# Four range maxima of VectorE moved from the steps into the loading stage of a recurrent kernel

## The chip, the cores and the metric

The kernel runs on all 8 cores of one Trainium2 chip. The metric is the device time in microseconds (us) of one execution, which is that of the slowest core. The engines are named as in the profile: PE is TensorE (matmuls; PEld its weight loads), DVE is VectorE, ACT is ScalarE, POOL is GpSimd, SP is SyncE, whose queue issues nearly all DMAs.

## The reference

A gated recurrent unit over 2048 steps, for a batch of 2, with 512 inputs and 512 state elements; its output is added to x. Every fourth step the state passes through one more layer (the propagation) before it goes on:

```
comb = concat(x_t, h)
z = sigmoid(comb @ Wz + bz);  r = sigmoid(comb @ Wr + br)
h_cand = tanh(concat(x_t, r * h) @ Wh + bh)
h_new = (1 - z) * h + z * h_cand
h = tanh(h_new @ Wp + bp) if (t + 1) % 4 == 0 and t < T - 1 else h_new
y_t = h_new;  out = x + y
```

## The kernel before, in words

**Work.** Each core makes one quarter of one sequence. The recurrence is cut into short chunks that run side by side as columns of one state, each begun some steps early so that it forgets where it began. A core has 65 "own" columns, which make its output with full precision, and 64 "past" columns, which cover the sequence ahead of its share roughly and check the beginnings. All columns go through 29 steps, n = 0 to 28; after steps 0, 4, 8, ... 28 both sets go through the propagation. Step n + 1 begins from its result (`pass_state`, `past_pass_state`).

**Precision.** PE works on f16. A weight or value is split into a high part (`w_hi`, `x_hi`, `h_hi`) and a low part (`w_lo`, `x_lo`, `h_lo`). From step 14 on (the propagation from step 12 on) the own columns take the products high x high, low x high and high x low; before that high x high alone. So a gate of the own columns is 16 or 48 matmuls.

**Range maxima.** For a check at the end DVE takes the largest absolute value of 20 pieces: two of `x_hi`, fourteen of `w_hi` (halves of the seven weight blocks) and four of `past_hi`. `peak(i)` (L682) makes one of them with one `tensor_reduce` into `peaks`. Nobody waits for a maximum before step 27, where `check_ranges` reads them all. In the kernel before, one maximum stands at the end of DVE's work for each of the steps 1 to 4 and 12 to 27. The order is by hand: `PEAK_STEPS` and `PAST_PEAKS` name the steps. Pieces are taken in their order, so steps 1 and 2 have the two of `x_hi`.

**Engines and order.** Every engine runs its instructions in program order and waits on semaphores; nothing is scheduled by a tool. In a step, PE makes the gates R and Z (`own_gate`), the candidate (`own_candidate`), the same for the past columns, and between them the `fill`s: x's products for the past columns, which wait for no state and so cover the time in which ACT and DVE work on it. Some fills serve two steps at once (`PAIRED`), and steps above 24 reuse R and Z sums kept in the ring (`reuses`). ACT makes sigmoid and tanh (`gate`, `past_gate`, `own_passed`), DVE the state (`reset`, `keep_state`, `new_state`, `past_reset`, ...).

**Around a propagation.** At the end of a step n that is a multiple of four, DVE makes `h_hi` and the rest of its state, and its `peak`. PE makes `own_pass(n)` (into `spare`), `past_candidate(n)` and the fills of step n + 1; ACT makes `prop` (L472) from `own_pass`'s sum. DVE then corrects one column where a sequence begins (`begin`, L651, at some steps) and scales `prop` into `h_hi` (L751). `own_gate(n + 1, R)` waits for that.

**Loading.** SP fetches x, the seven weight blocks and four past pieces into a ring of six slots, in the order of `ARRIVALS`; a slot is refilled when ACT's high part and DVE's low part (`split_w`, L437 on ACT, L632 on DVE) of the old block are done (waits at L382, issue at L386). PE meanwhile makes x's products for the own columns as 24 units of 12 matmuls (`x_unit`, L1077, L1080, L1083) into two banks of `spare`. Each unit's sum is emptied by a `keep` into `x_sums`, on ACT (L443) for even units below 20 and on DVE (L643) for odd ones; unit u needs the bank of unit u - 2. Between the keeps ACT and DVE split the weight blocks. ACT converts the first past piece (`split_past`, L505) between the keeps of units 8 and 10. The units 20 to 23 belong to steps 1 to 3.

Of the kernel before, what the change touches and what calls it, by code (L numbers as in the profile page):

```python
# [46 lines left out]
FULL_FROM, PASS_FULL_FROM = 14, 12  # L47
assert FULL_FROM % PROP == 2 and PASS_FULL_FROM % PROP == 0 and PASS_FULL_FROM < FULL_FROM
QUADS = STEPS // PROP + 1
LAST = STEPS - 1  # L50
# [50 lines left out]
W_PIECES, PAST_PIECES, OWN_PIECES = 2 * W_BLOCKS, PAST_PARTS, OWN_PARTS  # L101
PEAKS = W_PIECES + OWN_PIECES + PAST_PIECES + 1


PEAK_STEPS = [1, 2, 3, 4, PASS_FULL_FROM] + list(range(PASS_FULL_FROM + 1, LAST))
PAST_PEAKS = [17, 18, 19, 22]
assert len(PEAK_STEPS) == PEAKS - 1 and len(PAST_PEAKS) == PAST_PIECES
SPLIT_AHEAD = 2
assert PAST_FOLD > SPLIT_AHEAD

# [8 lines left out]
def gru_kernel(nc, x_own_in, x_past_in, x_seq_in, w_in, vecs_in, marks_in, out):  # L119
    ctx = ExitStack()  # L120
    with ctx:
# [134 lines left out]
        def highs_to(b):  # L256

            return KT + W_ORDER.index(b)
# [22 lines left out]
        def arrival(kind, n):  # L281
            return ARRIVALS.index((kind, n))

        def staged(i):

            kind, n = ARRIVALS[i]
            if kind == "w":
                return ring[:, i % SLOTS, :].rearrange("p (k n) -> p k n", k=KT)
            return ring[:, i % SLOTS, 0:PAST_FOLD * KT * PAST_BLOCKS].rearrange("p (t k c) -> p t k c", t=PAST_FOLD, k=KT)
# [14 lines left out]
        def kept_sums(u):  # L304
            g, part, m = UNITS[u]
            return x_sums[:, g, part * OWN_FOLD:(part + 1) * OWN_FOLD, m, :]
# [127 lines left out]
        def _(act):  # L434
# [4 lines left out]
            def keep(u):  # L439

                act.wait_ge(x_summed, u + 1)
                g, _, m = UNITS[u]
                nc.scalar.activation(kept_sums(u), x_banks[u % 2], ACT.Identity, bias=bias_seed[:, g, m:m + 1]).then_inc(x_kept[u % 2], 1)  # L443
# [182 lines left out]
        def _(dve):  # L626
            def split_w(b, half):

                dve.wait_ge(loaded[arrival("w", b)], 16)
                dve.wait_ge(w_hi_ready, highs_to(b))  # L630
                some = slice(half * HALF, (half + 1) * HALF)
                nc.vector.scalar_tensor_tensor(w_lo[:, b, some], staged(arrival("w", b))[:, some], W_SCALE, w_hi[:, b, some], ALU.mult, ALU.subtract).then_inc(w_lo_ready, 1)  # L632
# [7 lines left out]
            def keep(u):  # L640
                dve.wait_ge(x_summed, u + 1)
                g, _, m = UNITS[u]
                nc.vector.tensor_scalar(kept_sums(u), x_banks[u % 2], bias_seed[:, g, m:m + 1], None, ALU.add).then_inc(x_kept[u % 2], 1)  # L643
# [26 lines left out]
            def piece(i):  # L670

                if i < OWN_PIECES:
                    return x_hi[:, i * OWN_FOLD:(i + 1) * OWN_FOLD], AX.XYZ
                i -= OWN_PIECES
                if i < W_PIECES:
                    return w_hi[:, i // 2, i % 2 * HALF:(i % 2 + 1) * HALF, :], AX.XY
                n = i - W_PIECES
                return past_hi[:, n * PAST_FOLD:(n + 1) * PAST_FOLD], AX.XYZ

            def peak(i):  # L680
                src, axes = piece(i)
                nc.vector.tensor_reduce(peaks[:, i:i + 1], src, axes, ALU.max, apply_absolute_value=True).then_inc(peak_ready, 1)  # L682
# [129 lines left out]
            split_x(2)  # L812
            keep(3)
            split_w(C, 0)
            keep(5)
            split_w(C, 1)
            keep(7)
            split_w(R, 0)
            keep(9)
            split_w(R, 1)  # L820
            keep(11)
            split_w(P_BLOCK, 0)
            first_state()
# [13 lines left out]
            split_w(H_BLOCK + C, 0)  # L837
            split_w(H_BLOCK + C, 1)
            keep(19)
            peaks_sought = 0  # L840
            for n in range(1, STEPS):
                if after_prop(n):
                    if n > 1:
# [17 lines left out]
                if n in PAST_PEAKS:  # L861
                    dve.wait_ge(past_hi_ready, past_highs_to((PAST_PEAKS.index(n) + 1) * PAST_FOLD - 1))
                    peak(OWN_PIECES + W_PIECES + PAST_PEAKS.index(n))
                elif n in PEAK_STEPS:
                    peak(peaks_sought)
# [343 lines left out]
```

## Time and profile before

| | us |
|---|---|
| median of 3 runs | 238.46 |
| lowest and highest | 237.9, 238.63 |
| the profiled execution | 238.85 |
| its span, slowest core (core 5) | 237.0 |
| spans of the eight cores | 234.4 to 237.0 |
| PE busy (share of the span) | 216.9 (92%) |
| DVE busy | 184.6 (78%) |
| ACT busy | 154.1 (65%) |
| POOL busy | 32.3 (14%) |

A trace gives for each instruction its start from the span's beginning and its duration. A row of a timeline shows start, duration, engine, line, operation, what it writes and reads, how many were merged, and in brackets how long the engine was idle before it and who ended that. Instructions of one engine overlap by some hundredths at their ends, so the distance of two starts is less than a duration. The span is that of the slowest core, and the profiled execution's own time is 1.85 above it. A matmul's end is modelled; where PE starts after idle time is not.

### The profile page before, as it was taken

How to read it: one execution, taken by the hardware profiler on the slowest of the kernel's cores; microseconds unless marked ns; L12 is line 12 of the kernel's file. 1: busy time of each engine (PE TensorE's matmuls, PEld its weight loads, DVE VectorE, ACT ScalarE, POOL GpSimd, SP SyncE). 2: the span in 40 equal slices, each digit the busy share in tenths (PEclk: the TensorE clock that was granted, in tenths of full speed). 3: DMA queues.
4: the chain of work that ended last, by engine and by line, in shares of the span. 5: the costliest groups of instructions: out<-in, count | busy, mean ns of one | idle time of the engine just before them, and what ended most of it. 6: DMA issues, size and time to landing. Idle time of an engine off the chain costs nothing.

```text
span 237.0 us, 13084 instructions; the slowest of 8 cores (234.4 to 237.0 us)
## 1 busy us (share of the span) xinstructions
PE 216.9 (92%) x5852; PEld 205.3 (87%) x5852; DVE 184.6 (78%) x418; ACT 154.1 (65%) x385; POOL 32.3 (14%) x47
## 2 busy tenths in 40 slices
PE   2399979999989998999999999999999999889894
PEld 1178768889989998899899989999999999889893
DVE  0466569868997887889866876988878887888886
ACT  3465787567778886987865764775547656476641
POOL 0000000021222222243100000000013321133110
PEclk9999999999999999999999999999999999999999
DMA  5999999100000000000000000000000000200020
GB/s 97 225 279 337 329 325 317 75 4 3 3 3 6 3 6 4 4 6 3 6 3 6 4 3 6 3 6 3 7 3 4 6 3 6 93 6 3 3 73 22
DMA packets 5529, 13.57 MB, mean 57 GB/s; under 512 B 608, under 2 KB 3808, under 8 KB 4704
## 3 DMA queue, kind: packets, MB, share of 16 engines
q1 hardware_dynamic: 5184, 12.70, 17.4%
q8 instruction: 48, 0.79, 1.4%
q14 instruction: 9, 0.07, 0.1%
q10 hardware_dynamic: 288, 0.01, 0.1%
HBM read 11.66 MB, written 1.05 MB: 54 GB/s over the span
## 4 chain that ended last, share of the span: by engine, by line
PE 70%; DVE 9%; DMA 8%; ACT 4%; SPq 4%; issue 4%; DVEq 0%
PE own_bank L967 36%; PE past_bank L967 27%; DMA ring<-x_past_in 8%; PE spare L967 2%; SPq L373 2%; DVE peaks L682 2%; PE spare L1077 2%; PE spare L1083 2%; PE spare L1080 2%; DVE h_hi L720 1%; DVE taken L714 1%; ACT cand L448 1%; SPq L386 1%; SPq L375 1%; ACT w_store L437 1%
## 5 line engine op out<-in xcount | busy, mean ns | idle before, releaser
L967 PE MATMUL own_bank<-h_hi,w_store 128*128 128x65 f16 x1392 | 51.3, 193 | 4.1 <-DVE h_hi L751 1.6
L967 PEld LDWEIGHTS own_bank<-h_hi,w_store 128*128 128x128 f16 x1392 | 46.2, 97 | 5.5 <-issue 5.3
L967 PE MATMUL past_bank<-past_hi,w_store 128*128 128x64 f16 (+2 forms) x1008 | 46.2, 200 | 0.5 <-issue 0.4
L967 PEld LDWEIGHTS past_bank<-past_hi,w_store 128*128 128x128 f16 x1008 | 39.8, 98 | 0.8 <-issue 0.7
L491 ACT ACTIVATE own_bank<-x_sums 128x260 f32<-128x260 f32 x84 | 32.4, 392 | 4.4 <-DVE x_sums L643 2.4
L967 PE MATMUL past_bank<-past_h,w_store 128*128 128x64 f16 x912 | 34.3, 194 | 0.3
L967 PEld LDWEIGHTS past_bank<-past_h,w_store 128*128 128x128 f16 x912 | 30.3, 98 | 0.8 <-issue 0.4
L967 PE MATMUL own_bank<-rh_hi,w_store 128*128 128x65 f16 x688 | 25.4, 193 | 0.7 <-DVE rh_hi L698 0.5
L967 PEld LDWEIGHTS own_bank<-rh_hi,w_store 128*128 128x128 f16 x688 | 23.0, 97 | 1.4 <-issue 1.2
L448 ACT ACTIVATE cand<-own_bank 128x260 f32<-128x260 f32 x28 | 10.8, 385 | 18.0 <-PE own_bank L967 18.0
L411 POOL TENSOR_TENSOR past_zh<-past_z,past_h 128x256 f32<-128x256 f32 x13 | 8.8, 678 | 95.7 <-ACT past_z L459 95.7
L714 DVE SCALAR_TENSOR_TENSOR taken<-cand,z_gate 128x260 f32<-128x260 f32 x28 | 12.0, 430 | 12.5 <-ACT cand L448 11.7
L1077 PE MATMUL spare<-x_hi,w_store 128*128 128x272 f16 x96 | 16.2, 290 | 6.0 <-ACT x_hi L518 4.0
L448 ACT ACTIVATE r_gate<-own_bank 128x260 f32<-128x260 f32 x28 | 10.8, 386 | 15.7 <-PE own_bank L967 15.3
L967 PE MATMUL own_bank<-h_lo,w_store 128*128 128x65 f16 x480 | 19.4, 193 | 0.0
L967 PE MATMUL past_bank<-past_rh,w_store 128*128 128x64 f16 x448 | 17.9, 193 | 0.3 <-issue 0.3
L462 ACT ACTIVATE past_bank<-bias_seed 128x256 f32<-128x256 f32 (+1 forms) x35 | 16.8, 480 | 1.1
L682 DVE TENSOR_REDUCE peaks<-w_store 128x1 f32<-128x1024 f16 x14 | 16.9, 1209 | 0.0
L1077 PEld LDWEIGHTS spare<-x_hi,w_store 128*128 128x128 f16 x96 | 8.9, 100 | 9.2 <-issue 3.2
L632 DVE SCALAR_TENSOR_TENSOR w_store<-ring,w_store 128x1024 f16<-128x1024 f32 x12 | 14.5, 1220 | 2.9 <-ACT w_store L437 2.9
L967 PEld LDWEIGHTS own_bank<-h_lo,w_store 128*128 128x128 f16 x480 | 16.6, 97 | 0.0
L1080 PE MATMUL spare<-x_lo,w_store 128*128 128x272 f16 x96 | 16.0, 291 | 0.0
(100 smaller groups left out, 376.9 us busy)
## 6 DMA issues: line engine op xcount, KB each, us to landing
ring<-w_in SPq DMA_DIRECT2D x6, 1024.0 KB, 14.5
ring<-x_past_in SPq DMA_DIRECT2D x4, 780.0 KB, 11.5
ring<-w_in SPq DMA_DIRECT2D x4, 256.0 KB, 8.1
x_own<-x_own_in SPq DMA_DIRECT2D x2, 272.0 KB, 7.6
x_own<-x_own_in SPq DMA_DIRECT2D x1, 544.0 KB, 7.9
out<-y SPq DMA_DIRECT2D x1, 512.0 KB, 3.3
out<-y SPq DMA_DIRECT2D x1, 384.0 KB, 3.4
out<-y SPq DMA_DIRECT2D x1, 128.0 KB, 1.7
```

The costliest lines, as they stand in the source:

```text
L373: sp.dma_start(staged(0)[:, :, m * P:(m + 1) * P], w_in[:, Z, :, m * P:(m + 1) * P]).then_inc(w_first_loaded[m], 16)
L411: nc.gpsimd.tensor_tensor(past_zh[:], past_z[:], past_h[:], ALU.mult).then_inc(past_zh_ready, 1)
L448: nc.scalar.activation(dst[:], own_sums[g], func, scale=1.0 / SUM_SCALE).then_inc(own_done[g], 1)
L462: nc.scalar.activation(*past_seed(n + 1, g), ACT.Copy).then_inc(past_seeded[g], 1)
L491: nc.scalar.activation(own_sums[g], x_sums[:, g, phase, :, first:first + OWN], ACT.Copy).then_inc(seeded[g], 1)
L632: nc.vector.scalar_tensor_tensor(w_lo[:, b, some], staged(arrival("w", b))[:, some], W_SCALE, w_hi[:, b, some], ALU.mult, ALU.subtract).th ...
L682: nc.vector.tensor_reduce(peaks[:, i:i + 1], src, axes, ALU.max, apply_absolute_value=True).then_inc(peak_ready, 1)
L714: nc.vector.scalar_tensor_tensor(taken[:], cand[:], X_SCALE, z_gate[:], ALU.mult, ALU.mult).then_inc(taken_ready, 1)
L967: return nc.tensor.matmul(dst, weights, v, start=False, stop=True, skip_group_check=True)
L1077: nc.tensor.matmul(x_banks[u % 2], w_hi[:, g, k, outs], x_hi[:, phases, k, :], start=k == 0, stop=False, skip_group_check=True)
L1080: nc.tensor.matmul(x_banks[u % 2], w_hi[:, g, k, outs], x_lo[:, phases, k, :], start=False, stop=False, skip_group_check=True)
L1083: last = nc.tensor.matmul(x_banks[u % 2], w_lo[:, g, k, outs], x_hi[:, phases, k, :], start=False, stop=k == KT - 1, skip_group_check=True)
```

## The change

Four maxima, of the pieces 0 to 3 (both of `x_hi` and both halves of weight block R), are taken in the loading stage, one each ahead of DVE's keeps of units 5, 7, 9 and 11. The steps keep sixteen. The ends of the steps 12, 16, 20 and 24 have none any more. The steps 1 to 4 now take pieces 4 to 7, all of them weights. The number of maxima and all other instructions are as before.

```diff
-PEAK_STEPS = [1, 2, 3, 4, PASS_FULL_FROM] + list(range(PASS_FULL_FROM + 1, LAST))
+EARLY_PEAKS = 4
+PEAK_STEPS = [1, 2, 3, 4, 13, 14, 15, 17, 18, 19, 21, 22, 23, 25, 26, 27]
 PAST_PEAKS = [17, 18, 19, 22]
-assert len(PEAK_STEPS) == PEAKS - 1 and len(PAST_PEAKS) == PAST_PIECES
+assert len(PEAK_STEPS) + EARLY_PEAKS == PEAKS - 1 and len(PAST_PEAKS) == PAST_PIECES
...
             split_x(2)
             keep(3)
             split_w(C, 0)
+            peak(0)
             keep(5)
             split_w(C, 1)
+            peak(1)
             keep(7)
             split_w(R, 0)
+            peak(2)
             keep(9)
             split_w(R, 1)
+            peak(3)
             keep(11)
...
-            peaks_sought = 0
+            peaks_sought = EARLY_PEAKS
             for n in range(1, STEPS):
```

## Rows read from the trace of the kernel before

**Rows 1.** The page's first part: busy us, share of the span and instructions of each engine.
```profile
PE 216.9 (92%) x5852; PEld 205.3 (87%) x5852; DVE 184.6 (78%) x418; ACT 154.1 (65%) x385; POOL 32.3 (14%) x47
```

**Rows 2.** The list of cores: span and mean granted TensorE clock of three of them.
```profile
core 2: 236.4 us, clock 0.997
...
core 5: 237.0 us, clock 1.000
...
core 7: 235.8 us, clock 0.996
```

**Rows 3.** Waits of PE, core 5, from 130 us: total us, times, longest.
```profile
PE own_bank L967 <- DVE h_hi L751: 1.6, 3, 0.7
```

**Rows 4.** Timeline, core 5, step 16: start, us, engine, line, out<-in, count [idle before <-releaser].
```profile
140.20 0.39 ACT L472 ACTIVATE prop<-spare 128x260 f32<-128x260 f32 x1 [0.29 <-PE spare L967]
140.28 1.21 DVE L682 TENSOR_REDUCE peaks<-w_store 128x1 f32<-128x1024 f16 x1
...
141.41 0.22 DVE L651 SCALAR_TENSOR_TENSOR prop<-prop,marks,begin_state 128x4 f32<-128x4 f32 x1
...
142.11 1.13 PE L967 MATMUL own_bank<-h_hi,w_store 128*128 128x65 f16 x32 [0.59 <-DVE h_hi L751]
```

**Rows 5.** Timeline, core 5, step 20.
```profile
171.36 0.39 ACT L472 ACTIVATE prop<-spare 128x260 f32<-128x260 f32 x1 [0.30 <-PE spare L967]
...
173.00 1.13 PE L967 MATMUL own_bank<-h_hi,w_store 128*128 128x65 f16 x32 [0.32 <-DVE h_hi L751]
```

**Rows 6.** Timeline, core 5, step 24.
```profile
202.01 1.21 DVE L682 TENSOR_REDUCE peaks<-w_store 128x1 f32<-128x1024 f16 x1
...
202.71 0.39 ACT L472 ACTIVATE prop<-spare 128x260 f32<-128x260 f32 x1 [0.65 <-PE spare L967]
...
203.14 0.22 DVE L651 SCALAR_TENSOR_TENSOR prop<-prop,marks,begin_state 128x4 f32<-128x4 f32 x1
...
203.84 1.13 PE L967 MATMUL own_bank<-h_hi,w_store 128*128 128x65 f16 x32 [0.70 <-DVE h_hi L751]
```

**Rows 7.** Instructions that write peaks, core 5: duration ns min/median/max, first and last start.
```profile
L682 DVE TENSOR_REDUCE peaks<-x_hi x2: 1276/1276/1276, 52.8 to 58.4; 128x1 f32<-128x1088 f16 x2
```

**Rows 8.** Timelines of DVE, PE and ACT, core 7, loading.
```profile
20.76 1.23 DVE L632 SCALAR_TENSOR_TENSOR w_store<-ring,w_store 128x1024 f16<-128x1024 f32 x1 [1.71 <-ACT w_store L437]
21.90 0.49 DVE L643 TENSOR_SCALAR x_sums<-spare,bias_seed 128x272 f32<-128x272 f32 x1
22.31 1.22 DVE L632 SCALAR_TENSOR_TENSOR w_store<-ring,w_store 128x1024 f16<-128x1024 f32 x1
...
21.13 0.62 PE L1077 MATMUL spare<-x_hi,w_store 128*128 128x272 f16 x4
...
22.52 0.62 PE L1077 MATMUL spare<-x_hi,w_store 128*128 128x272 f16 x4
...
27.68 1.52 ACT L505 ACTIVATE past_hi<-ring 128x1560 f16<-128x1560 f32 x1
```

**Rows 9.** Timelines of DVE and PE, core 5, loading.
```profile
34.30 0.50 DVE L643 TENSOR_SCALAR x_sums<-spare,bias_seed 128x272 f32<-128x272 f32 x1 [0.93 <-PE spare L1083]
...
42.77 0.49 DVE L643 TENSOR_SCALAR x_sums<-spare,bias_seed 128x272 f32<-128x272 f32 x1
...
43.33 0.64 PE L1077 MATMUL spare<-x_hi,w_store 128*128 128x272 f16 x4 [0.20 <-DVE x_sums L643]
```

**Rows 10.** Timelines of ACT and PE, core 5, loading.
```profile
29.36 1.53 ACT L505 ACTIVATE past_hi<-ring 128x1560 f16<-128x1560 f32 x1 [1.59 <-DMA ring<-x_past_in]
...
31.31 0.64 PE L1077 MATMUL spare<-x_hi,w_store 128*128 128x272 f16 x4 [1.70 <-ACT x_sums L443]
```

**Rows 11.** Waits of SP's queue to 60 us, and DMA share (last but one) by stretch, core 5.
```profile
SPq L382 <- DVE w_store L632: 18.4, 3, 9.2
...
40.00:42.00 2.00, 2.00 (x19) 1.68 (x18) 1.97 (x6) 1.62 (x3) 0.00 (x0) 1.00 0.96 340
```

**Rows 12.** Timeline of PE, core 5, its first units.
```profile
13.07 1.11 PE L1077 MATMUL spare<-x_hi,w_store 128*128 128x272 f16 x4
```

## The prediction

> **What bounds the kernel now.** The page's first part comes first: TensorE (PE) is busy for 92% of the span and VectorE (DVE) for 78% [rows 1]. An instruction of DVE costs time only where PE waits for it, and the question is where. The list of cores comes second: the run ends with its slowest core, core 5 at 237.0 us, with core 2 at 236.4 and core 7 at 235.8 [rows 2]. The profiled execution took 238.85 us, 1.85 more than core 5's span and 0.39 above the median of 238.46. Third, the waits of PE from 130 us on: it waits for h_hi of L751 (the state after a propagation) three times, 1.6 us in all [rows 3]. PE's own timeline puts these at the steps after 16, 20 and 24; after step 12 there is none.
>
> **What is removed.** At a step n that is a multiple of four PE makes the propagation's product, ACT the tanh (prop), and DVE scales it into h_hi (L751), for which the next step's gates wait. Behind the old step DVE has a range maximum of 1.21 us to do first.
> - Step 16 [rows 4]: prop starts at 140.20, the maximum at 140.28, and DVE comes to prop only at 141.41, 1.13 after the maximum's start. PE starts at 142.11 after 0.59 idle, so its other work (fills for the past columns) lasted to 141.52. Without the maximum DVE can start 0.43 after prop's start (that distance is seen in [rows 6]), at 140.63, and PE 0.70 later (142.11 - 141.41), at 141.33. That is before 141.52, so the fills set the end and the whole **0.59** goes.
> - Step 20 [rows 5]: prop at 171.36, PE at 173.00 after 0.32 idle. By the same distances 171.36 + 0.43 + 0.70 = 172.49, before 172.68 where the fills end. **0.32** goes.
> - Step 24 [rows 6]: here PE waits longest, 0.70, but the maximum is not the cause. It starts at 202.01 and would free DVE at 203.14 (+1.13); prop starts at 202.71 and is there at 203.14 too. Step 25 has no fill for R or Z ahead of its gates, since it reuses sums kept earlier, so PE has less cover than at steps 17 and 21 and waits for the tanh of its own product. I take **0**; the ends are 0 and 0.1.
> - Step 12: none of the three waits is here [rows 3], so **0**; the maximum hides behind two fills.
>
> After each stall the chain runs from PE's own products, so what PE gains it keeps: no DMA is awaited after the loading, and the later waits (the one of step 24 among them) follow PE's own pace. Sum of the gain: 0.91 us on every core. Bounds: 0, if another wait takes the place, and 1.61, if the one of step 24 goes too.
>
> **What is added.** Four maxima in DVE's loading sequence: two over x_hi (1.28 us each [rows 7]) and two over weights (1.21). DVE overlaps the tail of one instruction with the next by 0.08, so they take 1.20, 1.20, 1.13 and 1.13 of its time: 4.66 us. The steps 1 and 2 in exchange get a weight's maximum for one over x_hi, 0.07 less each, beside PE's work: 0.
>
> Each lies ahead of a keep (L643) that empties a bank of x sums; PE's unit u needs the keep of unit u - 2. (A unit is 12 matmuls into such a bank.) On core 7 [rows 8] unit 6 starts at 21.13 and unit 7 at 22.52, 1.39 later and without a wait. DVE starts the low half at 20.76, the keep of unit 5 at 21.90 (1.14 later) and the next low half at 22.31 (0.41 later). With a maximum between them the keep starts at 23.10. From a keep's start to PE's start behind it are 0.56 (42.77 to 43.33 on core 5 [rows 9]): unit 7 starts at 23.66, **1.14 late**. The other three do not add to that: DVE's turn is then 0.41 + 1.14 + 1.20 = 2.75 (2.68 with a weight's maximum), and PE's two units take 2 x 1.39 = 2.78. It is close, but PE's turn is the longer.
>
> Whether the 1.14 lasts depends on ACT, which keeps unit 10 behind its conversion of the first past piece:
> - On core 7 that conversion starts at 27.68 without a wait for the DMA [rows 8]. Nothing absorbs, and everything up to the end moves by 1.14. Core 7 then: 235.8 + 1.14 - 0.91 = **236.0**.
> - On core 5, the slowest, the piece came late: ACT waited 1.59 for it, and PE 1.70 for ACT [rows 10]. A lateness of at most 1.20 fits into the 1.59, with 0.39 to spare, and unit 12 starts at 31.31 as before. The keep of unit 11, which unit 13 needs, starts three turns after that of unit 5. Counted from core 7's 23.10, it is near 31.3 (23.10 + 3 x 2.75), and with 0.56 it is in time for 31.31 + 1.39 = 32.70. What DVE is late by then goes into the idle time ahead of its next keep, at 34.30 after 0.93 idle [rows 9], which still waits for PE's sum. Added on core 5: **0**. Core 5 then: 237.0 - 0.91 = **236.1**.
> - Core 2, the second slowest, is between the two: at worst 236.4 + 1.14 - 0.91 = 236.6.
>
> SP's queue is moved past as well: it waits for DVE's low halves before it refills a slot of the ring [rows 11], and the last weight block's fetch is now issued 1.20 later, the past pieces behind it up to 1.6. I cost that at nothing: the DMA engines are 0.96 busy even at 40 to 42 us [rows 11], so the fetch stands behind bytes that were queued before it. Were that cover gone, it would land 1.20 later, and no row shows ACT waiting for that block now. POOL does nothing of weight here, and PE's and ACT's programs stay as they are.
>
> **Sum.** The slowest core goes from 237.0 to 236.1, so the profiled execution from 238.85 to 237.95. Carried to the median: 238.46 - 0.9 = **237.6 us**.
>
> **The rivals.**
> 1. The delay stays on the core that ends last. In an execution where the first past piece lands in time everywhere, the slowest core is one like core 2 or 7, and it gets -0.91 with 0.2 to 1.14 added: -0.7 to +0.23. For it: core 7 ends at 236.0 by my own sum, 0.1 behind core 5, and core 2 may reach 236.6. Against: the late piece is what made the slowest core slow. The time: 237.8 to 238.7, with 238.2 in the middle. Most of it is no measurable change.
> 2. Another wait takes the place after steps 16 and 20 (the low part of the state, or a seed that ACT writes), so nothing is won, and the delay on cores like 7 is paid: up to 238.46 + 1.14 = 239.6. It is slower from the point where less than about 0.4 of the 0.91 arrives. Against: the gates begin with 32 matmuls that need the high part alone (x32 at 142.11 [rows 4]), which leaves DVE about a microsecond for the low part.
> 3. PE's clock falls in the new pause before unit 7. PE ran at the lower of its two levels (1.2 GHz) early on, just after it had begun to work: four matmuls of 272 columns at 13.07 took 1.11 us, against 0.62 at 22.52, the higher level (2.4 GHz), while the granted clock read 1.00 throughout [rows 8, 12]. Two units at the lower level would cost 2 x 3 x (1.11 - 0.62) = 2.9: 238.46 - 0.91 + 2.9 = 240.5, slower. It decides if a pause of 1.14 is enough. Against: core 5's pause of 1.70 was followed by four matmuls in 0.64 [rows 10], still the higher level. The Trainium skill, TensorE: Matmul & The Clock Gate, section "Loop structure matters more than you think", says that a loop which leaves TensorE idle for a transfer lets the clock drop; by that rule the change adds a pause in the wrong place. The trace does not bear it out for a pause of this length.
>
> **How the numbers follow.** The forecast (gain kept, delay hidden on the core that ends last) has 0.52 and spans 237.1 to 238.0: from 1.3 less, when part of step 24's wait goes too, to 0.5 less, when 0.4 of the loading delay is left over. Rival 1 has 0.35, rival 2 0.09, rival 3 0.02; 0.02 is left for things unseen. A measurement of this kernel can tell 0.3%, 0.7 us, from no change: faster means below 237.7, slower above 239.2. Nearly all of the forecast (0.45) and a small part of rival 1 (0.05) lie below 237.7: 0.50. Slower is half of rival 2, rival 3 and the unseen: 0.07. Same is the rest, 0.43. The range is 237.1 to 238.8: it takes in rival 1 to its end and leaves out the rest of rivals 2 and 3. The forecast's own range is 237.1 to 238.0.
>
> **What would show it.** In the new trace PE's list of waits should hold one wait for L751, of 0.70 after step 24, and no 0.59 and 0.32. Unit 7 should start about 1.1 behind a keep on DVE on a core like 5 or 7, units 8 to 11 without a further stall; unit 12 should be late on cores whose first past piece came early and on time on the others. The wait for h_hi after step 24 should not be shorter. Wrong would be: stalls of more than 0.3 at units 9, 11 or 13 (DVE's turn is longer than PE's), a wait of the propagation on h_lo or a seed, matmul groups of 1.11 after unit 7, or a slowest core that had hidden nothing.

## The result and the profile after

The changed kernel takes **237.47 us** (median of 9 runs, 236.98 to 238.04) where the kernel before, run beside it, takes 238.43: a ratio of **0.9968, 95% interval 0.9953 to 0.9983**. By the ratio that is 0.32% or 0.8 us faster (0.4 to 1.1), where 237.6 and a gain of 0.9 had been forecast. Single executions of either kernel run some per cent longer, with a lower granted clock on the cores of one die; the ratios leave these out, the medians do not. The profiled execution took 237.47 us with a span of 235.6, so 1.87 lies outside the span, as before.

The list of cores of the changed kernel (span and mean granted TensorE clock), three of its eight lines; core 3 is now the slowest:

```profile
core 0: 234.5 us, clock 0.996
...
core 3: 235.6 us, clock 1.000
...
core 5: 235.3 us, clock 1.000
```

The eight spans lay between 234.4 and 237.0 before and lie between 234.5 and 235.6 now. Their mean fell from 235.74 to 235.05, by 0.69. Split at the first r gate of step 1 (ACT's first sigmoid that reads `own_bank`), the mean of the part before it rose from 44.70 to 45.34 (+0.64) and that of the part behind it fell from 191.04 to 189.71 (-1.33). These are one execution each. In a second profiled execution of the changed kernel ("the changed kernel once more", below) the part behind is 189.70 again, but the part before it is 44.89 (+0.19 only): what the loading costs varies from one execution to the next.

**The steps.** PE's waits on core 5 from 129 us on (total us, times, longest), changed kernel. The wait for `h_hi` after a propagation (L752, before L751) was there three times [rows 3] and is there once:

```profile
PE own_bank L972 <- DVE h_hi L752: 0.7, 1, 0.7
```

Timeline of core 5 around the propagation of step 16, changed kernel (start, us, engine, line, operation, out<-in, count, idle before and its releaser):

```profile
139.58 0.39 ACT L473 ACTIVATE prop<-spare 128x260 f32<-128x260 f32 x1 [0.30 <-PE spare L972]
...
139.85 1.06 PE L972 MATMUL past_bank<-past_hi,w_store 128*128 128x128 f16 x16
140.00 0.23 DVE L652 SCALAR_TENSOR_TENSOR prop<-prop,marks,begin_state 128x4 f32<-128x4 f32 x1 [0.26 <-ACT prop L473]
...
140.26 0.30 DVE L752 TENSOR_SCALAR h_hi<-prop 128x260 f16<-128x260 f32 x1
...
140.74 1.14 PE L972 MATMUL own_bank<-h_hi,w_store 128*128 128x65 f16 x32
```

And of the same core around step 20:

```profile
169.99 0.39 ACT L473 ACTIVATE prop<-spare 128x260 f32<-128x260 f32 x1 [0.30 <-PE spare L972]
...
170.41 0.30 DVE L752 TENSOR_SCALAR h_hi<-prop 128x260 f16<-128x260 f32 x1 [0.26 <-ACT prop L473]
...
171.15 1.14 PE L972 MATMUL own_bank<-h_hi,w_store 128*128 128x65 f16 x32
```

In both, DVE comes to `prop` 0.42 after its start (1.21 at step 16 before [rows 4]), and PE starts without idle time, 1.16 after `prop`. Before it was 1.91 after it at step 16 (142.11 - 140.20 [rows 4]) and 1.64 at step 20 (173.00 - 171.36 [rows 5]). So PE gains 0.75 and 0.48, not the 0.59 and 0.32 of its idle times. The median over the eight cores says the same: from the r gate of step 16 to that of step 17 it is 9.48 instead of 10.22, from 20 to 21 it is 9.51 instead of 9.98.

Where the further 0.16 lay is seen when the old row of the last fill before the wait is set beside the one above. Timeline of core 5, PE alone, kernel before:

```profile
140.47 1.06 PE L967 MATMUL past_bank<-past_hi,w_store 128*128 128x128 f16 x16
142.11 0.25 PE L967 MATMUL own_bank<-h_hi,w_store 128*128 128x65 f16 x3 [0.59 <-DVE h_hi L751]
```

The same 16 matmuls "take" 1.06 in both. In the changed kernel the next group starts 0.89 behind their start (140.74 - 139.85), 0.17 ahead of their end. Before, the idle time was counted from that end (141.53), and so the real loss was 1.64 - 0.89 = 0.75 and not 0.59. The Trainium skill, Perfetto Trace Analysis, section "Summary: the profiler window per engine type", has it that TensorE's reported end is an estimate; the trace agrees, by this 0.17.

Step 24, same core, changed kernel:

```profile
200.86 0.39 ACT L473 ACTIVATE prop<-spare 128x260 f32<-128x260 f32 x1 [0.65 <-PE spare L972]
...
201.28 0.23 DVE L652 SCALAR_TENSOR_TENSOR prop<-prop,marks,begin_state 128x4 f32<-128x4 f32 x1 [1.04 <-ACT prop L473]
...
201.99 1.13 PE L972 MATMUL own_bank<-h_hi,w_store 128*128 128x65 f16 x32 [0.70 <-DVE h_hi L752]
```

DVE is now idle for 1.04 ahead of `prop`, and nothing is won: PE waits 0.70 as before [rows 6]. From r gate to r gate it is 10.47 with the maximum and without.

**The loading.** Timelines of DVE, PE and ACT on core 3, changed kernel:

```profile
20.34 1.23 DVE L633 SCALAR_TENSOR_TENSOR w_store<-ring,w_store 128x1024 f16<-128x1024 f32 x1 [2.16 <-ACT w_store L438]
21.49 1.28 DVE L683 TENSOR_REDUCE peaks<-x_hi 128x1 f32<-128x1088 f16 x1
22.68 0.49 DVE L644 TENSOR_SCALAR x_sums<-spare,bias_seed 128x272 f32<-128x272 f32 x1
...
25.42 0.49 DVE L644 TENSOR_SCALAR x_sums<-spare,bias_seed 128x272 f32<-128x272 f32 x1
...
20.67 0.64 PE L1082 MATMUL spare<-x_hi,w_store 128*128 128x272 f16 x4 [0.25 <-ACT x_sums L444]
...
23.23 0.64 PE L1082 MATMUL spare<-x_hi,w_store 128*128 128x272 f16 x4 [0.99 <-DVE x_sums L644]
...
24.63 0.62 PE L1082 MATMUL spare<-x_hi,w_store 128*128 128x272 f16 x4
...
28.41 1.52 ACT L506 ACTIVATE past_hi<-ring 128x1560 f16<-128x1560 f32 x1
```

Unit 7 starts 2.56 behind unit 6 (20.67 to 23.23) where it was 1.39 on core 7 before [rows 8]: 1.17 late, with 1.14 forecast. It starts 0.55 behind its keep (0.56 forecast). Unit 8 follows at PE's own rhythm (24.63), and DVE's turn is 2.74 (22.68 to 25.42; 2.75 forecast). No unit from 8 to 13 waits for DVE on any core. The wait of unit 7 is not the same everywhere: from core 0 to core 7 it is 0.28, 0.70, 0.24, 0.99, 0.85, 0.99, none and 0.22, since how late DVE is by then depends on when the blocks came. ACT starts the first past piece on all eight cores without a wait for the DMA. On core 5 the piece landed at 27.37, not at 29.34 as in the profiled execution of before. SP's later refills cost nothing that the rows show: on core 5 the second past piece is issued at 30.18 instead of 28.58 and lands at 39.86, where it landed at 40.64.

**What was not foreseen** stands at unit 19. ACT, DVE and PE of core 5, changed kernel:

```profile
36.45 1.90 ACT L438 ACTIVATE w_store<-ring 128x2048 f16<-128x2048 f32 x1
...
37.69 0.49 DVE L644 TENSOR_SCALAR x_sums<-spare,bias_seed 128x272 f32<-128x272 f32 x1
38.87 1.22 DVE L633 SCALAR_TENSOR_TENSOR w_store<-ring,w_store 128x1024 f16<-128x1024 f32 x1 [0.68 <-ACT w_store L438]
...
42.62 0.49 DVE L644 TENSOR_SCALAR x_sums<-spare,bias_seed 128x272 f32<-128x272 f32 x1
43.17 0.64 PE L1082 MATMUL spare<-x_hi,w_store 128*128 128x272 f16 x4 [0.62 <-DVE x_sums L644]
```

The kernel before, ACT and DVE of core 5 at the same place:

```profile
37.02 1.90 ACT L437 ACTIVATE w_store<-ring 128x2048 f16<-128x2048 f32 x1
...
38.25 0.49 DVE L643 TENSOR_SCALAR x_sums<-spare,bias_seed 128x272 f32<-128x272 f32 x1
39.03 1.23 DVE L632 SCALAR_TENSOR_TENSOR w_store<-ring,w_store 128x1024 f16<-128x1024 f32 x1 [0.29 <-ACT w_store L437]
```

PE waited 0.20 for this keep before [rows 9] and waits 0.62 now, on all eight cores; units 12 to 19 take 12.43 instead of 12.02, 0.41 more. It begins at the low half of H-block Z (L633 at 38.87): ACT's high half of that block had started at 36.45, so DVE's follows 2.42 behind, where it was 2.01 before (37.02 to 39.03). DVE had nothing else to do: its wait for ACT is an instruction of its own, which the trace records at 38.39 when ACT is done, and the low half starts 0.48 after that, where it is 0.07 before. It is the start of an instruction that is late, on an idle engine.

### The profile page after: what moved, and what is told of

It reads as the page before. It is cut to its first block, busy times and chain, and to the rows that moved or that the text cites. A ratio compares the mean times of both kernels' runs of the same rounds, so it can differ in the third digit from the quotient of the medians.

```text
span 235.6 us, 13084 instructions; the slowest of 8 cores (234.5 to 235.6 us)
## 1 busy us (share of the span) xinstructions
PE 216.9 (92%) x5852; PEld 204.8 (87%) x5852; DVE 184.4 (78%) x418; ACT 153.7 (65%) x385; POOL 32.3 (14%) x47
## 4 chain that ended last, share of the span: by engine, by line
PE 76%; DVE 8%; ACT 4%; DMA 4%; issue 4%; SPq 3%; DVEq 0%; ACTq 0%
PE own_bank L972 36%; PE past_bank L972 28%; DMA ring<-w_in 4%; PE spare L972 4%; PE spare L1082 3%; PE spare L1088 3%; PE spare L1085 3%; ACT w_store L438 2%; DVE h_hi L721 1%; SPq L374 1%; DVE taken L715 1%; DVE peaks L683 1%; ACT cand L449 1%; SPq L372 1%; SPq L376 1%
## 5 line engine op out<-in xcount | busy, mean ns | idle before, releaser
L633 DVE SCALAR_TENSOR_TENSOR w_store<-ring,w_store 128x1024 f16<-128x1024 f32 x12 | 14.5, 1220 | 2.9 <-ACT w_store L438 2.9
L449 ACT ACTIVATE z_gate<-own_bank 128x260 f32<-128x260 f32 x28 | 10.6, 380 | 8.1 <-PE own_bank L972 8.1
```

The source lines that it names most:

```text
L449: nc.scalar.activation(dst[:], own_sums[g], func, scale=1.0 / SUM_SCALE).then_inc(own_done[g], 1)
```

## The experiments

Two questions: how large the cost in the loading is by itself and which maximum makes it, and what the 0.41 at unit 19 is. "Keep 5" is DVE's keep of unit 5. Ratios are to the kernel before in the same comparison, with their 95% interval. The distances are medians over the eight cores.

**Extra early maxima** (the kernel before, its own twenty maxima where they were, and four more in the loading stage that nobody reads):

```diff
+            def extra_peak(i):
+                src, axes = piece(i)
+                nc.vector.tensor_reduce(extra[:, i:i + 1], src, axes, ALU.max, apply_absolute_value=True)
...
             split_w(C, 0)
+            extra_peak(0)
             keep(5)
             split_w(C, 1)
+            extra_peak(1)
             keep(7)
             split_w(R, 0)
+            extra_peak(2)
             keep(9)
             split_w(R, 1)
+            extra_peak(3)
             keep(11)
```

> The kernel before, with the same four maxima added in the loading stage as extra work (written to a tile that nobody reads) and none taken out of the steps. It shows the cost alone. Theory: unit 7 late by 0.2 to 1.1 according to the core, no further wait at units 8 to 11, 0.41 more at unit 19; step 16, 20 and 24 take 10.22, 9.98 and 10.47 us as before. Time above the kernel before by 0.6 to 1.5, near 239.4. Rival (the three later maxima do not fit in DVE's turn): waits of more than 0.3 at units 9, 11 or 13 and over 2 us in all, 240.5 or more. Rival (a fast core hides it): under 0.3 above.

Measured: 239.38 us against 238.46, ratio 1.0048 (1.0028 to 1.0068), some 1.1 us slower. The steps stay as they were (10.22 from 16 to 17, 10.00 from 20 to 21). PE's waits on core 7, 18 to 60 us (L1086 is the unit):

```profile
PE spare L1086 <- DVE x_sums L644: 1.6, 2, 1.0
```

The two are unit 7 (0.99) and unit 19 (0.62), and units 12 to 19 take 12.43. On the eight cores unit 7 waits from none to 0.99, in the mean 0.61. The part ahead of the first r gate takes 45.34 in the mean over the cores (44.70 before), the part behind it 190.88 (191.04 before). So the cost of the change stands in the loading stage, and the 0.41 belongs to it and not to the steps.

**Three turns, 7, 9 and 11** (the changed kernel without the first early maximum; step 12 has its own again):

```diff
-EARLY_PEAKS = 4
-PEAK_STEPS = [1, 2, 3, 4, 13, 14, 15, 17, 18, 19, 21, 22, 23, 25, 26, 27]
+EARLY_PEAKS = 3
+PEAK_STEPS = [1, 2, 3, 4, 12, 13, 14, 15, 17, 18, 19, 21, 22, 23, 25, 26, 27]
...
             split_w(C, 0)
-            peak(0)
             keep(5)
             split_w(C, 1)
-            peak(1)
+            peak(0)
             keep(7)
...
```

> The changed kernel without the maximum ahead of the keep of unit 5: three early ones, ahead of the keeps of units 7, 9 and 11, and step 12 has its maximum again. Theory: the delay enters only at the first place, since DVE was already late there, and a maximum behind step 12 costs nothing. Then unit 7 does not wait, no unit from 8 to 13 waits more than 0.1, steps 16 and 20 stay at 9.48 and 9.51, step 12 at 7.5 as before. Time 0.3 to 0.9 below the changed kernel's, near 236.9; ratio to the kernel before 0.993 to 0.995. Rival (the delay only moves to the next place): unit 9 waits 0.5 or more and the time is that of the changed kernel, 237.5.

Measured: 236.96 us, ratio 0.9937 (0.9911 to 0.9962). PE's waits on core 5, 18 to 60 us:

```profile
PE spare L1081 <- DVE x_sums L644: 0.2, 1, 0.2
```

Unit 7 waits for DVE on no core, unit 19 waits 0.20 as before, and the steps keep their gain (9.48 and 9.50). Three maxima of 1.2 on an engine that paces PE's units cost nothing that these rows show. DVE's timeline on core 5 shows what carries them:

```profile
21.14 1.22 DVE L633 SCALAR_TENSOR_TENSOR w_store<-ring,w_store 128x1024 f16<-128x1024 f32 x1
22.27 1.28 DVE L683 TENSOR_REDUCE peaks<-x_hi 128x1 f32<-128x1088 f16 x1
23.50 0.50 DVE L644 TENSOR_SCALAR x_sums<-spare,bias_seed 128x272 f32<-128x272 f32 x1
24.50 1.23 DVE L633 SCALAR_TENSOR_TENSOR w_store<-ring,w_store 128x1024 f16<-128x1024 f32 x1 [0.50 <-ACT w_store L438]
```

Between its keeps DVE has a turn as long as two units of PE (2.78), and a split and a maximum fit. Core 6 is the slowest here (235.4, the others 233.6 to 234.5): its first past piece landed at 28.62 and ACT waited 1.46 for it. In this execution a late piece did set the slowest core.

**Two turns, 9 and 11** (the maxima of steps 16 and 20 alone are moved; steps 12 and 24 have theirs again):

```diff
-EARLY_PEAKS = 4
-PEAK_STEPS = [1, 2, 3, 4, 13, 14, 15, 17, 18, 19, 21, 22, 23, 25, 26, 27]
+EARLY_PEAKS = 2
+PEAK_STEPS = [1, 2, 3, 4, 12, 13, 14, 15, 17, 18, 19, 21, 22, 23, 24, 25, 26, 27]
...
             split_w(C, 0)
-            peak(0)
             keep(5)
             split_w(C, 1)
-            peak(1)
             keep(7)
             split_w(R, 0)
-            peak(2)
+            peak(0)
             keep(9)
             split_w(R, 1)
-            peak(3)
+            peak(1)
             keep(11)
```

> Only the maxima of the steps 16 and 20 are moved, ahead of the keeps of units 9 and 11; the steps 12 and 24 keep theirs. Theory: the maximum behind step 24 is ready with the tanh it stands before and costs 0 to 0.1, so step 24 takes 10.47 us with it (10.47 without it too) and the time is within 0.2 of the variant with three early maxima, near 236.9. Rival (step 24's maximum costs something after all): step 24 takes 0.2 or more longer than in the changed kernel.

Measured: 237.07 us, ratio 0.9949 (0.9931 to 0.9967), not to be told from three turns. From step 24 to 25 it is 10.47 with the maximum in place, and unit 19 waits 0.20. The moves from steps 12 and 24 bring nothing that can be measured; those from 16 and 20 bring all of the gain.

**One extra, the first** (the kernel before with one more maximum, ahead of keep 5):

```diff
             split_w(C, 0)
+            extra_peak(0)
             keep(5)
```

> The kernel before with one extra maximum alone, ahead of the keep of unit 5 (written to a tile that nobody reads). Theory: this one brings the whole delay of unit 7 that the four bring (PE waits 0.2 to 1.0 there), nothing after it up to unit 18, and 0.20 at unit 19. Time 0.2 to 0.9 above the kernel before, near 238.9, and 0.4 below the variant with four extra ones (239.38). Rival (the delay builds up over the four): unit 7 waits under a quarter of what it does with four, and the time is that of the kernel before.

Measured: 239.33 us, ratio 1.0044 (1.0016 to 1.0072). Timelines of DVE and PE, core 5:

```profile
20.63 1.28 DVE L687 TENSOR_REDUCE extra<-x_hi 128x1 f32<-128x1088 f16 x1
21.82 0.49 DVE L644 TENSOR_SCALAR x_sums<-spare,bias_seed 128x272 f32<-128x272 f32 x1
...
23.97 0.50 DVE L644 TENSOR_SCALAR x_sums<-spare,bias_seed 128x272 f32<-128x272 f32 x1 [0.53 <-PE spare L1089]
...
22.37 0.64 PE L1083 MATMUL spare<-x_hi,w_store 128*128 128x272 f16 x4 [0.99 <-DVE x_sums L644]
```

The first maximum alone makes the whole 0.99 at unit 7; by the next keep DVE is idle for 0.53 again. On the eight cores the wait is from none (on four) to 1.00, where 0.2 to 1.0 had been expected. Unit 19 waits 0.20, so the 0.41 is not this delay carried on. The time had been expected below that with four extra ones; the two intervals overlap, so that part is not resolved.

**Small early maxima.** The changed kernel, the four early maxima cut to a few columns each; its range check at the end thus sees only those columns of `x_hi` and of R.

```diff
+            def small_peak(i):
+                src = x_hi[:, i * OWN_FOLD, 0, 0:4] if i < OWN_PIECES else w_hi[:, 0, (i - OWN_PIECES) * HALF, 0:4]
...
-            peak(0)
+            small_peak(0)
             keep(5)
```

> The changed kernel with its four early maxima cut to a few columns each (they read 4 to 16 of 1024 or 1088 elements, so the check of ranges leaves most of pieces 0 to 3 out). DVE's program keeps the changed kernel's length and order, only the durations go. Theory (the first maximum's duration delays unit 7): unit 7 waits 0 to 0.15 for DVE instead of 0.2 to 1.0, and the steps 16 and 20 stay short (9.48 and 9.51 us from r gate to r gate, against 10.22 and 9.98 before). Time 0.3 to 0.9 below the changed kernel's, near 236.9. On the new, unforeseen 0.41 at unit 19 (PE waits 0.62 for DVE's keep instead of 0.20): if DVE is late there because of the work it carries over, the wait is back to 0.20; the rival, that it hangs on where the instruction stands in DVE's program, has it stay at 0.62.

It gave no time to use. On the cores 0 and 4 the kernel's own test of ranges fell out the other way, since the first columns of x hold no data there, and they computed everything a second time in the slow way: 95,992 us. The same with the last columns, which hold data:

```diff
+                src = x_hi[:, i * OWN_FOLD, 0, OWN_BLOCKS - 4:OWN_BLOCKS] if i < OWN_PIECES else w_hi[:, 0, (i - OWN_PIECES) * HALF, 0:4]
```

> As the first small variant (the four early maxima read 4 to 16 of 1024 or 1088 elements, so the check of ranges leaves most of pieces 0 to 3 out), but on columns that hold data on every core, so that the slow second way of computing isn't taken. DVE's program is as long as in the changed kernel. Theory: unit 7 waits at most 0.15 for DVE, step 16 and 20 at 9.48 and 9.51, time near 236.9. Unit 19: if its extra 0.41 hangs on DVE carrying work over, PE waits 0.20 there; if it hangs on the place in DVE's program, 0.62. Four added instructions gave 0.62 twice, two and three gave 0.20, so I now lean to the place: 0.62, and then a time of 237.1 to 237.3.

Measured: 237.36 us, ratio 0.9965 (0.9941 to 0.9989). PE's waits on core 5, 18 to 60 us:

```profile
PE spare L1086 <- DVE x_sums L644: 0.6, 1, 0.6
```

Unit 7 no longer waits, and **the 0.62 at unit 19 is still there**, with some 4.4 us of DVE's work taken out (the four maxima now take 0.15 each). It is not work that DVE is behind with. The time is that of the changed kernel within its interval, so it does not show what the wait at unit 7 is worth; 237.1 to 237.3 had been expected. What is left of the four maxima is that they are four more instructions.

**Steps 4, 16 and 20 free** (a version to keep: early maxima ahead of keeps 7, 9 and 11, as in the three turns, and step 4 gives one up instead of the steps 12 and 24):

```diff
-EARLY_PEAKS = 4
-PEAK_STEPS = [1, 2, 3, 4, 13, 14, 15, 17, 18, 19, 21, 22, 23, 25, 26, 27]
+EARLY_PEAKS = 3
+PEAK_STEPS = [1, 2, 3, 12, 13, 14, 15, 17, 18, 19, 21, 22, 23, 24, 25, 26, 27]
```

> Three early maxima, ahead of the keeps of units 7, 9 and 11, taken from the steps 4, 16 and 20; the steps 12 and 24 keep theirs. At step 4 PE waits up to 0.48 for h_hi of L751 in the kernel before, behind a maximum. Theory: that wait goes as at 16 and 20; from step 4 to 5 it takes 6.6 to 6.9 us instead of 7.25. Time 0.3 to 0.6 below the variant with 16 and 20 alone (237.07), near 236.6. Rival (something else is late at step 4, since PE's matmuls of the past columns are followed by a wait for code there on some cores): 7.25 stays and so does the time.

The rows that had suggested it, core 5 of the changed kernel at step 4, where the maximum does delay `h_hi`:

```profile
68.78 0.39 ACT L473 ACTIVATE prop<-spare 128x260 f32<-128x260 f32 x1
...
69.15 1.21 DVE L683 TENSOR_REDUCE peaks<-w_store 128x1 f32<-128x1024 f16 x1
...
70.28 0.29 DVE L752 TENSOR_SCALAR h_hi<-prop 128x260 f16<-128x260 f32 x1
...
70.71 1.13 PE L972 MATMUL own_bank<-h_hi,w_store 128*128 128x65 f16 x32 [0.20 <-DVE h_hi L752]
```

Measured: 236.3 us against 238.03, ratio 0.9909 (0.9877 to 0.9942). From step 4 to 5 it is 6.89 (6.61 to 7.16 over the cores) instead of 7.25. The cores 5 and 6 have the 7.16, and there PE also pauses for 0.39 in the middle of the fill ahead of the gates, with nothing in the profile that it waits for. Run again, beside the changed kernel:

> The variant with three early maxima (ahead of the keeps of units 7, 9 and 11) and none at the steps 4, 16 and 20, against the changed kernel in the same call. Theory: it saves the delay of unit 7 (0.2 to 1.1 by the core), the 0.41 at unit 19 and 0.1 to 0.65 at step 4: 0.7 to 1.3 below the changed kernel, near 236.3.

Measured: 236.4 us, ratio 0.9913 (0.9886 to 0.994), where the changed kernel beside it takes 237.58.

**Steps 3, 4, 16 and 20 free** (step 3's maximum too is moved; the four early ones now stand ahead of the keeps 1, 7, 9 and 11):

```diff
-PEAK_STEPS = [1, 2, 3, 4, 13, 14, 15, 17, 18, 19, 21, 22, 23, 25, 26, 27]
+PEAK_STEPS = [1, 2, 12, 13, 14, 15, 17, 18, 19, 21, 22, 23, 24, 25, 26, 27]
...
+            peak(0)
             keep(1)
...
             split_w(C, 0)
-            peak(0)
             keep(5)
```

> As the one with the steps 4, 16 and 20 free, and step 3 too: four early maxima, one in the idle time ahead of DVE's first keep (2 us of it), three ahead of the keeps of units 7, 9 and 11. At step 3 PE waits 0.34 for rh_hi behind a maximum. Theory: that wait goes as well, unit 7 stays on time, and the time is 0.3 to 0.5 below that variant, near 236.2. On unit 19: four instructions are added ahead of it, so if the place in DVE's program makes the 0.41, it comes here too (0.62, and the time is near 236.6); if DVE's lateness makes it, it is 0.20, as DVE is on time here.

Measured: 236.52 us, ratio 0.9936 (0.9907 to 0.9965), not better. From step 3 to 4 it stays 6.12: on core 5 PE waits less for `rh_hi` (0.2, not 0.3), yet something else sets that step; what it is stays open. And unit 19 waits 0.20, although four instructions were added, where a theory of the mere number had asked for 0.62.

**One more instruction** (the changed kernel with a memset of one column ahead of the first keep):

```diff
             dve.wait_ge(bias_ready, 1)
+            nc.vector.memset(extra[:], 0.0)
             keep(1)
```

> The changed kernel with one more instruction of DVE, a memset of one column, ahead of its first keep. Its duration lies in idle time. Theory (DVE pauses for 0.41 between the 58th and the 59th record of its program, whatever they are): in the changed kernel these are the wait for ACT's high part and the low half behind it, so the pause is paid in full. One place further on, the pause falls ahead of that wait for ACT and is hidden in it: PE waits 0.20 at unit 19 instead of 0.62 on all cores, and the rest stays (unit 7 late, steps 16 and 20 at 9.48 and 9.51). Time 0.2 to 0.5 below the changed kernel's in this call. Rival (DVE's lateness in the loading stage makes the 0.41): 0.62 stays.

Measured: 238.09 us, ratio 0.9995 (0.9976 to 1.0015); unit 19 waits 0.62 on all cores. The expectation fell. The changed kernel once more beside it:

> The changed kernel itself, on the same chip and in the same call as the two others, as what they are compared with: near 237.5, ratio to the kernel before 0.995 to 0.998. PE waits 0.62 at unit 19 on every core and 0.2 to 1.0 at unit 7 on most.

Measured: 237.58 us, ratio 0.9986 (0.9968 to 1.0004), with 0.61 to 0.62 at unit 19 on all cores. The gain of the change is thus smaller here than in its first comparison; the two intervals overlap.

The records of DVE, waits included, tell why the memset proved nothing. Ahead of the first keep stands a wait that is an instruction of its own in the changed kernel; a memset (or a maximum) put there takes that wait over, and the count does not rise. Counted on core 5 from DVE's first record, which is number 0, the low half of H-block Z has these numbers, with the distance from the record ahead of it and to the one behind it, in us:

| kernel | number | from the one ahead | to the one behind | wait at unit 19 |
|---|---|---|---|---|
| before | 55 | 0.07 | 0.04 | 0.20 |
| one extra, the first | 56 | 0.07 | 0.04 | 0.20 |
| two turns | 57 | 0.07 | 0.04 | 0.20 |
| three turns; steps 4, 16, 20 free | 58 | 0.07 | 0.45 to 0.46 | 0.20 |
| steps 3, 4, 16, 20 free | 58 | 0.07 | 0.46 | 0.20 |
| changed; extra early; small early; one more | 59 | 0.47 to 0.48 | 0.05 | 0.60 to 0.62 |

In the last three lines 0.4 us stand between records 58 and 59. Where the split is record 58, they pass while it runs for 1.22; where it is 59, they delay it. With two turns record 58 is a wait recorded while the split runs, record 59 starts 1.10 later, and a pause between them would not be seen. The two first lines do not bear the number out: with one extra maximum the records 58 and 59 start 0.25 apart, and in the kernel before (`h_hi` of the propagation and a wait) 0.02 apart, on all eight cores. So a pause between these two is seen where three or four instructions stand ahead of it, and the theory of a fixed number is a fit to these. The last run puts it to the test once more.

**One record more** (the changed kernel with the memset behind the first keep, where there is no wait to take over):

```diff
             keep(1)
+            nc.vector.memset(extra[:], 0.0)
             prepare()
```

> The changed kernel and a memset of one column between DVE's keep of unit 1 and the begin_state behind it. In the run with the memset ahead of the keep of unit 1 the memset took over a wait that had been an instruction of its own, so that run did not add to DVE's count of recorded instructions; here it does. Theory: DVE pauses 0.41 us between its recorded instructions 58 and 59 of core 5, counted from its first, whatever they are; the low half of H-block Z is then number 60 instead of 59 and starts 2.0 us after ACT's high half instead of 2.41, the pause lies in a wait that is there anyhow, PE's wait at unit 19 is 0.20 instead of 0.62, unit 12 to 19 takes 12.02 instead of 12.43, and the time falls by 0.4 (from 0.9986 of the kernel before to near 0.997, at the limit of what can be told). Rival: the pause belongs to the four maxima or to the low half of H-block Z itself; unit 19 then still waits 0.62. Unit 7 is late as in the changed kernel under both, and the distances of steps 16 to 17 and 20 to 21 stay 9.48 and 9.50.

Measured: unit 19 waits 0.21 on the cores 4 to 7 and 0 to 0.04 on the cores 0 to 3, whose PE ran slower. DVE of core 5, where the split is now record 60:

```profile
37.75 0.50 DVE L645 TENSOR_SCALAR x_sums<-spare,bias_seed 128x272 f32<-128x272 f32 x1 [0.20 <-PE spare L1090]
38.75 1.22 DVE L634 SCALAR_TENSOR_TENSOR w_store<-ring,w_store 128x1024 f16<-128x1024 f32 x1 [0.50 <-ACT w_store L439]
```

ACT's high half starts at 36.74, so DVE's follows 2.01 behind, as in the kernel before, and 0.07 behind its wait, on all eight cores. An instruction more has taken the delay of this split away. Units 12 to 19 did not go back to 12.02: they take 12.81 on core 5. In this run the granted clock on core 5 was 0.81 from 20 to 33 us, 0.86 from 33 to 36 and 1.00 from 36 us on, and at 0.81 the units run 1.67 apart instead of 1.39. The time is 240.22 us against 240.43 beside it, ratio 0.998 (0.9956 to 1.0003): 0.4 us can't be told in it. So the pause is shown by the rows and not by the time. Where it went is not seen: between the records 58 and 59 DVE waits for ACT here.

## Why the prediction was right, and where it was not

- **Steps 16 and 20** (forecast 0.59 and 0.32). The mechanism is as forecast: the fills set the start, PE is not idle. The terms were mis-sized, by the step "PE starts at 142.11 after 0.59 idle, so its other work ... lasted to 141.52": measured 0.74 and 0.47, together 1.21 instead of 0.91, since the end of that work is modelled 0.17 too late.
- **Steps 24 and 12** (forecast 0 and 0). Shown: 10.47 from step 24 to 25 with and without the maximum, 7.50 after 7.52 from 12 to 13. The longest of the three waits was the one with nothing in it.
- **Unit 7** (forecast 1.14 late on a core like 7, from the first maximum alone). It is 1.17 on core 3, and the one-extra run shows that the first makes all of it. But "on a core like 5 or 7" was too simple: the idle times go from none to 0.99 within one execution, and core 7 waits 0.22 in the first profiled execution and not at all in the second.
- **The other three maxima fit** (turn 2.75 against 2.78). Shown: turn 2.74, and in the three turns they cost nothing.
- **"What DVE is late by then goes into the idle time ahead of its next keep", at a cost of 0.** This step failed. The lateness did go, but the added instructions cost 0.41 at unit 19 on all cores: a pause of DVE, which is idle there, stands ahead of an instruction that PE waits for. The place of the instruction makes it, not work (the small maxima and the one record more show that); what the pause itself is stays open.
- **Core 5 hides the delay in its late past piece: the slowest core loses 0.** This step is not borne out. No core had a late piece in the profiled execution of the changed kernel, the slowest, core 3, had hidden nothing (a sign of being wrong that the prediction had named), and its unit 7 waits 0.99. The condition of rival 1 held. That the slowest span fell all the same, by 1.4, is no proof of the hiding: it is the slowest of eight in one execution each, and core 5 before had a wait of 1.70 of its own.
- **The total.** That it came out near is in part luck: 0.30 more was won in the steps than forecast, and the loading cost something where nothing had been put. In the means over the cores, PE's waits for the first past piece were 0.51 before (0.89, 0.96, 0.51 and 1.70 on four cores) and are gone, those for unit 7 are 0.53 and new, and 0.41 comes at unit 19. That makes 0.53 + 0.41 - 0.51 = 0.43 of idle time, beside the measured +0.64 in that execution and +0.19 in the second. How much of the 0.51 the delay hid, and how much the pieces were simply earlier, stays open.
- **Rival 2** (another wait takes the place): refuted, PE starts without idle time after 16 and 20. **Rival 3** (the clock falls behind the pause): refuted, four matmuls take 0.64 behind a pause of 0.99 (core 3 at 23.23) and the granted clock is 1.00. **Rival 1** is not refuted: its time was 237.8 to 238.7, and the second comparison of the changed kernel and the one of its near copy (0.9986 and 0.9995 of 238.46, or 238.1 and 238.3) lie in it, while the first (0.9968, 237.7) lies in the forecast's own range. Their intervals overlap, and the runs do not decide between the two.

The parts: the extra early maxima cost 0.48% (0.28 to 0.68), the steps bring 1.21 of 238.4 or 0.51%, together -0.03%. The second comparison and that of the near copy hold this in their intervals; the first (-0.17 to -0.47%) only where the cost is at its lower end. What the change wins by itself is some third of a per cent at best. With the cost taken out (three turns) it is 0.6%, and with step 4 free in place of the steps 12 and 24 it is 0.9%.

## What to carry to other kernels

Work that is moved off a critical place costs nothing in a turn where the engine has as much slack as the work is long, and up to all of its length in a turn where the engine is late already. Here four such instructions cost 1.1 us with the first of them in the wrong turn, and three without it nothing measurable. By the rows 0.41 of the loading's cost is not the work but the place of an instruction in its stream (no comparison of times resolves it), so look for new waits behind the place of the change as well. Move only those that stand ahead of something late: two of the four brought everything, and another, at step 4, that was left in place would have brought more than the two that were moved for nothing. Size a stall of PE by starts, against the same two groups where nothing waits, and not by the idle time behind a modelled end.

## What the runs showed of the hardware

- With three or four instructions added ahead, DVE pauses about 0.41 us between its records 58 and 59, whether these are a split and a wait (three turns) or a wait and a split (changed kernel): seen in seven arrangements. In the kernel before these two records are 0.02 apart, so it is not shown to be a matter of the number alone. In the changed kernel no packet of the two queues that carry instructions begins in the pause on any core; the next begins 0.98 to 2.30 behind record 58. What the pause is, and where else it comes, stays open.
- The reported end of 16 matmuls of 128 columns lay 0.17 us behind the start of the next group, so an idle time of 0.59 was a loss of 0.75.
- Pauses of PE of 0.99 (core 3, changed kernel) and 1.70 us (core 5 [rows 10]) in the loading stage were followed by four matmuls in 0.64, with a granted clock of 1.00.
